# Attention tail: last query ahead of last value, a compact normaliser, queries normalised per token tile

**Profile.** One profiled execution on the slowest core, in us unless ns is written; L12 is line 12 of the kernel. 1 busy time (PEld: TensorE's weight loads), 2 busy tenths in 40 slices (PEclk: granted clock), 3 DMA queues, 4 the chain that ended last, 5 costly groups with the idle time before them and its releaser, 6 DMA issues.

```text
span 317.3 us, 4469 instructions; the slowest of 8 cores (314.2 to 317.3 us)
## 1 busy us (share of the span) xinstructions
PE 263.0 (83%) x1668; PEld 120.6 (38%) x1668; DVE 280.8 (88%) x390; ACT 246.2 (78%) x291; POOL 68.3 (22%) x74
## 2 busy tenths in 40 slices
PE   0220669779979998799999999898899999999974
PEld 0020423334434453354444443244344444444531
DVE  2599999997999999999995978994999999998965
ACT  4997889888899998499999969500698987879610
POOL 4050032000180007950000000025003033112243
PEclk9999967969999999799999999999999999999998
DMA  4999897000000001800000000000000000000003
GB/s 125 304 273 353 192 321 245 8 0 2 0 3 0 2 0 41 291 20 0 19 0 2 13 2 17 2 1 0 0 8 0 1 1 2 0 0 2 0 0 132
DMA packets 11269, 18.92 MB, mean 60 GB/s; under 512 B 1040, under 2 KB 3184, under 8 KB 11248
## 3 DMA queue, kind: packets, MB, share of 16 engines
q1 hardware_dynamic: 11248, 18.64, 18.9%
HBM read 17.59 MB, written 1.05 MB: 59 GB/s over the span
## 4 chain that ended last, share of the span: by engine, by line
DVE 37%; PE 27%; ACT 20%; issue 9%; POOL 3%; DMA 1%; DVEq 0%; SPq 0%; ACTq 0%; POOLq 0%
DVE leaves L690 15%; ACT leaves L504 14%; PE bank L1007 6%; PE bank L1009 6%; PE bank L1008 6%; PE bank L1206 4%; DVE ffn_words L732 2%; DVE stats L638 2%; POOL xh L400 2%; DVE w_split L673 2%; DVE bit_masks L684 2%; PE bank L1025 2%; DMA lut_f<-in_lut 1%; DVE w_split L989 1%; ACT w_split L471 1%
## 5 line engine op out<-in xcount | busy, mean ns | idle before, releaser
L504 ACT ACTIVATE leaves<-bit_masks,lut_s,lut_step 128x1024 f32<-128x1024 uint8 (+2 forms) x136 | 153.7, 1194 | 4.2 <-DVE bit_masks L684 3.2
L690 DVE COPY_PREDICATED leaves<-bit_masks,leaves 128x2048 f32<-128x2048 uint8 (+2 forms) x68 | 129.2, 1900 | 5.3 <-ACT leaves L504 3.9
L1007 PE MATMUL bank<-w_split,h_all 128*128 128x512 f16 x128 | 51.5, 403 | 2.9 <-DVE h_all L649 2.9
L1008 PE MATMUL bank<-w_split,h_all 128*128 128x512 f16 x128 | 51.5, 403 | 0.0
L1009 PE MATMUL bank<-w_split,h_all 128*128 128x512 f16 x128 | 51.3, 401 | 0.0
L1007 PE MATMUL bank<-h_all,ffn_words 128*128 128x512 f16 (+1 forms) x88 | 33.4, 379 | 0.8 <-DVE h_all L981 0.8
L1009 PE MATMUL bank<-h_all,ffn_words 128*128 128x512 f16 (+1 forms) x88 | 33.4, 379 | 0.0
L1008 PE MATMUL bank<-h_all,ffn_words 128*128 128x512 f16 (+1 forms) x88 | 33.4, 379 | 0.0
L420 POOL TENSOR_TENSOR w_split<-w_split 128x512 f16<-128x512 f32 (+1 forms) x11 | 18.4, 1675 | 68.4 <-ACT w_split L591 68.4
L392 POOL TENSOR_TENSOR rstd<-ve,half 128x4 f32<-128x4 f32 x4 | 7.1, 1776 | 96.3 <-DVE ve L645 96.3
L690 DVE COPY_PREDICATED leaves<-index_ring,leaves 128x1024 f32<-128x1024 uint8 (+2 forms) x17 | 22.5, 1324 | 0.7
(11 more groups left out here) (160 smaller groups left out, 426.6 us busy)
## 6 DMA issues: line engine op xcount, KB each, us to landing
ffn_words<-in_wmod SPq DMA_DIRECT2D x6, 1024.0 KB, 16.4
xg<-in_x SPq DMA_DIRECT2D x4, 1024.0 KB, 13.6
index_ring<-in_gu SPq DMA_DIRECT2D x10, 128.0 KB, 7.6
ffn_words<-in_kwT SPq DMA_DIRECT2D x1, 1024.0 KB, 13.9
ffn_words<-in_vwT SPq DMA_DIRECT2D x1, 1024.0 KB, 17.8
ffn_words<-in_qwT SPq DMA_DIRECT2D x1, 1024.0 KB, 15.2
xg<-in_owT SPq DMA_DIRECT2D x1, 1024.0 KB, 9.2
out<-xg SPq DMA_DIRECT2D x4, 256.0 KB, 2.2
```

Source lines behind the costliest of these rows:

```text
L504: act.activation(leaf[0:r, leaf_slot(u, k), 0:w * n], mask[0:r, u % 2, 0, 0:w * n], ACT.Identity, scale=lut_step[0:r, k:k + 1], bias=lut_s ...
L690: dve.copy_predicated(out[:, :, 0:w * n], on.to_broadcast([r, kept, w * n]), data[:, :, 0:w * n]).then_inc(picked, 1)
L1007: pe.matmul(dst, a_hi, b_hi, start=start, stop=False, skip_group_check=True)
L1008: pe.matmul(dst, a_hi, b_lo, start=False, stop=False, skip_group_check=True)
```

**Starting point.**

| what | value |
|---|---|
| time, median of 3 runs | 318.88 us (318.69 to 332.65) |
| the profiled execution's own time | 319.13 us |
| its span, slowest core (all: 314.2 to 317.3) | 317.3 us |
| PE, DVE, ACT, POOL busy | 83%, 88%, 78%, 22% of the span |
| the chain that ended last | DVE 37%, PE 27%, ACT 20%, issue 9% |
| granted TensorE clock, mean of this core | 0.964 |

**Reference program.**

```python
sa, ca, ga, sb, cb, gb = split(silu(c) @ wmod)          # ga, gb clamped away from 0
h = layernorm(x) * (1 + ca) + sa
qp, kp = elu(q) + 1, elu(k) + 1                         # q, k, v: projections of h, 16 heads of 32
kv = einsum('bhsd,bhse->bhde', kp, v)
z = einsum('bhsd,bhd->bhs', qp, kp.sum(axis=2))
attn = einsum('bhsd,bhde->bhse', qp, kv) / (z + 1e-6)
x = x + ga * (attn @ o_w.T + o_b)
h = layernorm(x) * (1 + cb) + sb
x = x + gb * (lut[down] @ (silu(lut[gate] @ h) * (lut[up] @ h)))
```

**Change tried.**

- The last query chunk and its activations go ahead of the last value tile.
- z is made for one tile of tokens in each strip of 32 rows (16 heads, two copies of each), 128 x 128 in all, where each strip held one chunk for 512 tokens. GpSimd writes its 0/1 pattern, and `COPIES` falls from 8 to 2. z is issued ahead of the transposes.
- The spread goes through a new `head_in` (16 heads to 512 channels), made on ScalarE, in 16 matmuls of 128 columns, and the first mean matmul comes ahead of it, the other three behind it.
- The queries are normalised by tiles of 128 tokens, all four chunks in one operation; the factor `ksq` moves into the gated mean.
- Filler matmuls ahead of the tail: 4 for 20. ScalarE's Silu warm-up comes behind the transposed mean. The lists of lookup counts are changed.

```diff
-COPIES = HEAD // PER_CHUNK
+COPIES = HEAD // HEADS
...
-WARM_MEAN, WARM_ROWS, WARM_GATE = 20, 7, 8
-HIGH_ON_ACT = [1, 1, 1, 1, 0, 0, 0, 1, 0, 1, 0, 1, 0, 1, 1, 0, 0]
-REST_ON_PE = [1, 1, 1, 1, 1, 1, 1, 0, 1, 0, 0, 1]
-DVE_PRE = [3, 4, 4, 8, 9, 11, 12, 12, 14]
-DVE_TILE = [15, 15, 15, 18, 19, 19, 21, 22, 23, 26, 26, 27, 29, 29, 29, 32, 32, 34, 34, 37, 40, 40, 40, 42, 43, 44, 48, 48, 48, 48, 49, 49]
-DVE_CHAIN = [50, 51, 51, 52, 53, 53, 53, 53]
-DVE_FFN = [54, 55, 58, 58, 62, 64, 64, 64, 67, 68, 69, 69, 75, 75, 75, 78, 78, 80, 80, 80, 85, 86]
-ACT_PRE = [11, 11, 18, 18, 26, 26, 30]
-ACT_TILE = [30, 30, 33, 34, 37, 37, 37, 42, 45, 48, 50, 51, 55, 56, 61, 61, 61, 63, 69, 69, 74, 74, 76, 78, 83, 86, 86, 86, 90, 91, 92, 92]
-ACT_CHAIN = [94, 94, 99, 99]
-ACT_FFN = [99, 99, 108, 108, 111, 111, 115, 118, 119, 120, 127, 127, 129, 130, 135, 138, 142, 142, 149, 149, 154, 154]
+WARM_MEAN, WARM_ROWS, WARM_GATE = 4, 7, 8
+HIGH_ON_ACT = [1, 1, 0, 1, 1, 0, 0, 0, 0, 0, 1, 1, 0, 0, 0, 1, 1]
+REST_ON_PE = [1, 1, 1, 1, 1, 1, 1, 0, 1, 0, 0, 0]
+DVE_PRE = [3, 4, 4, 5, 9, 11, 12, 13, 14]
+DVE_TILE = [14, 14, 16, 20, 20, 20, 21, 23, 23, 27, 27, 28, 29, 29, 29, 33, 33, 33, 33, 35, 37, 39, 39, 41, 42, 43, 45, 46, 46, 47, 49, 49]
+DVE_CHAIN = [49, 50, 51, 52, 52, 52, 53, 53]
+DVE_FFN = [55, 56, 57, 57, 61, 62, 63, 63, 65, 69, 69, 69, 73, 73, 74, 77, 77, 81, 82, 82, 86, 86]
+ACT_PRE = [10, 10, 19, 21, 24, 26, 31]
+ACT_TILE = [31, 31, 35, 35, 39, 39, 39, 42, 47, 49, 50, 54, 54, 60, 60, 61, 63, 63, 66, 68, 71, 74, 76, 76, 80, 81, 85, 86, 90, 90, 91, 96]
+ACT_CHAIN = [96, 96, 99, 100]
+ACT_FFN = [100, 104, 106, 106, 111, 111, 116, 116, 117, 118, 125, 126, 129, 133, 138, 142, 142, 142, 147, 148, 153, 154]
...
-        z_t = part(W, 6 * HID, F32, GROUP)
+        z_t = part(W, 6 * HID, F32, P)
...
-        head_out, head_in = sb("head_out", [P, P], F32), sb("head_in", [P, P], F32)
-        head_at = sb("head_at", [P, PER_CHUNK], F32)
+        head_out = sb("head_out", [P, P], F32)
+        head_in = kp[:, 0].rearrange("p (k n) -> p k n", k=KC)
+        head_at = sb("head_at", [P, HEADS], F32)
+        z_pick = mod_row[:, 0:KC * HEAD].rearrange("p (k n) -> p k n", k=KC)
...
+            pool.wait_ge(small_read, len(USES))
+            link(pool.memset(z_pick, 0.0))
+            for c in range(KC):
+                for i in range(PER_CHUNK):
+                    head = PER_CHUNK * c + i
+                    ins = pool.memset(z_pick[HEAD * i:HEAD * i + HEAD, c].rearrange("p (r h) -> p h r", r=COPIES)[:, head:head + 1], 1.0)
+            ins.then_inc(z_pick_ready, 1)
...
+                    if T == ALL_TILES - 1:
+                        q_acts(t)
...
-                    if g == OWN:
+                    if g == OWN and t < TILES - 1:
...
-            act.activation(c1(C_WARM), ct[:, 0:1], ACT.Silu)
+            act.wait_ge(head_at_ready, 1)
+            act.wait_ge(kv_done, ALL_TILES - 1)
+            act.activation(head_in.rearrange("p c (i e) -> p (c i) e", e=HEAD), head_at[:][:, :, None].to_broadcast([P, HEADS, HEAD]), ACT.Copy).then_inc(head_in_ready, 1)
             leaves_to(ACT_CHAIN[0])
+            act.wait_ge(z_done, 1)
+            act.activation(z_t, bank[2][:, 0:P], ACT.Copy, scale=float(COPIES), bias=COPIES * ATTN_EPS / SEQ).then_inc(z_read, 1)
+            leaves_to(ACT_CHAIN[1])
             act.wait_ge(attT_done, 1)
             act.activation(att_T.rearrange("p k n -> p (k n)"), bank[0][:], ACT.Copy).then_inc(attT_read, 1)
-            leaves_to(ACT_CHAIN[1])
-            act.wait_ge(z_done, 1)
-            act.activation(z_t, bank[2][:], ACT.Copy, scale=float(COPIES), bias=COPIES * ATTN_EPS / SEQ).then_inc(z_read, 1)
+            act.activation(c1(C_WARM), ct[:, 0:1], ACT.Silu)
...
-            link(dve.tensor_reduce(head_at[:], ident[:].rearrange("p (r i) -> p i r", i=PER_CHUNK), AX.X, ALU.add))
-            dve.tensor_copy(head_in[:].rearrange("p (i e) -> p i e", e=HEAD), head_at[:][:, :, None].to_broadcast([P, PER_CHUNK, HEAD])).then_inc(head_in_ready, 1)
+            link(dve.tensor_reduce(head_at[:], ident[:].rearrange("p (r h) -> p h r", h=HEADS), AX.X, ALU.add))
+            dve.sem_inc(head_at_ready, 1)
             for g in range(GROUPS):
                 for t in range(TILES):
                     T = TILES * g + t
@@ -928,12 +943,11 @@
             link(dve.tensor_copy(kv[:], kv_bank))
             link(dve.tensor_scalar(ksq[:], kv[:, :, HEAD], 1.0 / SEQ, None, ALU.mult))
-            qp_sum(TILES - 1)
-            own_rows = head_out[:].rearrange("p (i e) -> p e i", e=HEAD)[:, 0:1][:, None].to_broadcast([P, KC, COPIES, PER_CHUNK])
-            dve.tensor_tensor(zk[:].rearrange("p k (r i) -> p k r i", i=PER_CHUNK), own_rows,
-                              ksq[:][:, :, None, None].to_broadcast([P, KC, COPIES, PER_CHUNK]), ALU.mult).then_inc(zk_ready, 1)
+            dve.wait_ge(z_pick_ready, 1)
+            dve.tensor_tensor(zk[:], z_pick, ksq[:][:, :, None].to_broadcast([P, KC, HEAD]), ALU.mult).then_inc(zk_ready, 1)
             link(dve.tensor_scalar(krec[:], kv[:, :, HEAD], 1e-30, None, ALU.max))
             link(dve.reciprocal(krec[:], krec[:]))
+            qp_sum(TILES - 1)
             for c in range(KC):
                 sums = kv[:, c:c + 1, 0:HEAD].to_broadcast([P, PER_CHUNK, HEAD])
@@ -945,20 +959,23 @@
             def mean_gated(c):
                 dve.wait_ge(m_done, c + 1)
-                dve.tensor_tensor(m_sb[:, c], m_bank[c][:], ga_row[:], ALU.mult).then_inc(m_read, 1)
+                dve.scalar_tensor_tensor(m_sb[:, c], m_bank[c][:], ksq[:, c:c + 1], ga_row[:], ALU.mult, ALU.mult).then_inc(m_read, 1)
+
+            def normalised(t):
+                dve.wait_ge(spread_done, t + 1)
+                cut = qs[:, :, t * P:(t + 1) * P]
+                dve.tensor_tensor(cut, cut, spread_bank[t][:].rearrange("p (k n) -> p k n", k=KC), ALU.mult).then_inc(qn_done, 1)
             look_to(DVE_CHAIN[1])
             dve.wait_ge(z_read, 1)
             dve.reciprocal(z_t, z_t).then_inc(rec_done, 1)
             look_to(DVE_CHAIN[2])
             mean_gated(0)
-            mean_gated(1)
-            for c in range(KC):
-                if c >= 2:
-                    mean_gated(c)
-
-                dve.wait_ge(spread_done, c + 1)
-                dve.scalar_tensor_tensor(qs[:, c], qs[:, c], ksq[:, c:c + 1], spread_bank[c][:], ALU.mult, ALU.mult).then_inc(qn_done, 1)
+            normalised(0)
+            for c in range(1, KC):
+                mean_gated(c)
+            for t in range(1, TILES):
+                normalised(t)
             dve.wait_ge(xn_done, GROUPS * TILES)
             look_to(DVE_CHAIN[3])
@@ -1158,6 +1175,8 @@
                     for c in turned(g, t, 0):
                         xT(g + 1, c)
                     small_use(use_of(T))
+                    if T == ALL_TILES - 1:
+                        query(t)
                     if T >= 2:
                         value(T)
                     if T:
@@ -1167,42 +1186,47 @@
                             rest(g + 1, c)
                     for c in turned(g, t, 1):
                         xT(g + 1, c)
-                    if g == OWN:
+                    if g == OWN and t < TILES - 1:
                         query(t)
             key_values(ALL_TILES - 1)
             keep_busy(bank[3], WARM_MEAN)
-            pe.wait_ge(q_read, TILES - 1)
+            pe.wait_ge(zk_ready, 1)
+            pe.wait_ge(qp_done, KC)
+            for c in range(KC):
+                for t in range(TILES):
+                    last = pe.matmul(bank[2][HEAD * t:HEAD * t + HEAD, 0:P], zk[:, c], qs[:, c, t * P:(t + 1) * P], start=(c == 0), stop=(c == KC - 1),
+                                     tile_position=(0, HEAD * t), skip_group_check=True)
+            last.then_inc(z_done, 1)
             pe.wait_ge(att_done, 1)
             for c in range(KC):
                 last = pe.transpose(bank[0][:, c * P:(c + 1) * P], att[:, c], ident[:])
             last.then_inc(attT_done, 1)
-            pe.wait_ge(zk_ready, 1)
-            pe.wait_ge(qp_done, KC)
-            for c in range(KC):
-                last = pe.matmul(bank[2][HEAD * c:HEAD * c + HEAD], zk[:, c], qs[:, c], start=True, stop=True, tile_position=(0, HEAD * c), skip_group_check=True)
-            last.then_inc(z_done, 1)
             pe.wait_ge(attT_read, 1)
             pe.wait_ge(ow_in, 16)
             pe.wait_ge(small_read, len(USES))
-            for c in range(KC):
-
+            def mean_out(c):
                 pe.matmul(m_bank[c][:], att_T[:, c], ow[:, c], start=True, stop=True, skip_group_check=True).then_inc(m_done, 1)
-
+            mean_out(0)
             pe.wait_ge(head_in_ready, 1)
             pe.wait_ge(rec_done, 1)
             for c in range(KC):
-                rows = slice(HEAD * c, HEAD * c + HEAD)
-                pe.matmul(spread_bank[c][:], head_in[rows], z_t[rows], start=True, stop=True, tile_position=(HEAD * c, 0), skip_group_check=True).then_inc(spread_done, 1)
```

(13 more changed lines are left out.)

**Predicted.** One chain from the last key-value sums to the FFN's first operand was taken to bound the change: reciprocal done 197.9, spread 199.1, means 201.9, outputs 215.7, 2.0 us before the old end. Forecast 316.4 us, 313.5 to 319.5.

**Outcome.** Change in run time: +0.44%.

The changed kernel takes 319.88 us (median of 20 runs) against 318.53 us for the kernel before, run beside it: a ratio of 1.0044, 95% interval 1.0024 to 1.0064. It is slower, by a little and beyond the noise. The profiled execution took 321.39 us, with spans from 313.7 to 319.6 us over the cores, where the kernel before had 314.2 to 317.3. So the fastest core became a little faster, and the slowest, which is the metric, slower.

A forecast was written before the change was run, and what follows sets the result against it.

The forecast's parts named there:

- The sum for the restructured tail: From the last key-value sums to the output matmuls: reciprocal, spread, means and outputs end at 215.7, 2.0 us before the old end.
- give or take 1 us: The two casts moved off ScalarE and the new lookup counts may shift the time by 1 us either way.
- the other side: Fillers fall from 20 to 4; if three means and outputs, 16.5 us, run at lower clocks, 4 us are lost: 321 us.
- a reciprocal on a quarter of the columns: The z reciprocal on VectorE works on 128 columns in place of 512: about 0.85 us from 3.35, 2.5 us less.
- The order foreseen: On TensorE, three of the four means stand behind the spread, 2.8 us to 201.9, then unchanged output matmuls, 13.7 us.
- What the tail saves reaches the end: The FFN behind the tail keeps TensorE almost filled, longest listed wait 2.1 us, so the chain's saving should reach the end.
- a cast ahead of the z reciprocal: VectorE takes one more cast near the reciprocal, with a lookup select and masks; these fall beside other waits.
- The query order: The last query ahead of the last value makes the last key-value product wait for ScalarE, about 0.5 us.

**Why the prediction was wrong.**

The forecast was 316.4 us, 2.1 us faster than the kernel run beside it; the changed kernel took 319.88 us against 318.53, ratio 1.0044 (1.0024 to 1.0064). The sum for the restructured tail held, with a gain somewhat too small. What failed is what was put beside it as small: the lists of lookup counts, said to "give or take 1 us", took 2.4 to 2.8 us, and the loss from fewer filler matmuls, left out of the sum as "the other side", came and took 1.2 to 1.8 us.

Two figures of the prediction don't follow from its own working. Its sum takes 2.0 us off 318.88 us, which is 316.9 us and not 316.4; and the 4 us lost on the other side lead from 316.4 us to 320.4 and not 321. With either the measured time lies about 3 us or more above the forecast.

- *The last residual add was predicted 2.0 us earlier, led by a reciprocal on a quarter of the columns.* Right for the tail itself. The reciprocal fell from 3.35 to 0.95 us (0.85 was forecast), and where TensorE kept its clock the stretch from the copy of the key-value sums to the last residual add fell from 26.92 to 24.28 us, 2.6 us. The order foreseen, three means behind the spread and then the output matmuls, is what the trace shows. With the old lists and 12 fillers the kernel with the new tail took 315.85 us, 2.7 us faster than the kernel before (ratio 0.9918, 0.9900 to 0.9936); in that run the tail was another 0.5 us shorter.
- *What the tail saves reaches the end.* Right: from the last residual add to the end it takes 99.4 to 99.6 us before and after, on all cores but one.
- *The lists may give or take 1 us.* This is the larger of the two failures, a term mis-sized. In one direction they took 2.4 to 2.8 us: putting the old lists back cut the time from 318.21 to 315.85 us with 12 fillers, and from 319.88 to 317.06 us with 4. The counts put a pair of selects, 3.81 us, ahead of work on VectorE that TensorE waits for: it idled 2.0 us for the second norm's maximum in a stretch where the kernel before has no wait of 0.5 us or more, and the copy of the key-value sums came 1.49 us behind the last product's start, where it comes 0.59 us behind with the old lists put back. Together these are the whole of the 2.9 us by which the median core copied its sums later (191.8 us with the new lists, 188.9 with the old, 12 fillers in both). Moving only the one pair of selects ahead of the maximum did not help (319.25 against 318.21 us): the wait came back one tile later, 2.35 us long. A further 0.5 us went into a cast ahead of the z reciprocal, which the prediction said would fall beside other waits.
- *Fewer fillers may let the clock fall and cost 4 us, told as the other side and put at nothing in the sum.* It happened, at a smaller price. TensorE idled 2.04 us behind four fillers, and on four of eight cores the granted clock was at 0.50 of full speed, 1.2 GHz, for a part of the tail, which then took 26.4 to 27.2 us in place of 24.3. In the profiled execution the two cores that were last into the tail were among them, so the slowest core paid the full 2.9 us; in others it may pay less, and the executions that the ratio compares spread from 317.53 to 321.51 us. With 12 fillers alone they lay within 317.76 to 318.61 us, the median 1.67 us lower (the ratio to the kernel before went from 1.0044 to 0.9988, 1.8 us), with all eight tails at 24.3 us. The cause is the count and not the new tail: the kernel before with 4 fillers came out 2.9 us slower, ratio 1.0090 (1.0056 to 1.0125), with 4.04 us idle and a lower clock in all eight tails. The Trainium skill (TensorE: Matmul & The Clock Gate, Part 1: The HAM clock gate) says that a clock gate follows how busy the array has lately been and has a half and a full rate; the traces agree, with z at 1.93 us on a core whose granted clock was 0.50 then and 1.08 us on one at 1.00, in one execution. With the old lists and 4 fillers the idle time was 1.15 us and no tail of the profiled execution lost its clock, so the two losses are not independent: the late lists lengthen the idle time too. That kernel was still 1.2 us slower than with 12 fillers; whether its other executions lost the clock in the tail or in the last 10 us, where four cores of the profiled one did, stays open.
- *The query order delays the head by 0.5 us.* The wait is there, 0.48 us for the last value copy, but with the order put back the sums were copied no earlier (188.93 against 188.89 us), for VectorE was still at its selects. The time did not change (ratio 0.9922 against 0.9918).

So the main cause of the small loss is this: a tail that gains 2.7 us, less 2.4 to 2.8 us for lists that make VectorE late in front of it and inside it, less 1.2 to 1.8 us for fillers cut too far. As 2.7 − 2.4 − 1.7 = −1.4 us this leads from the kernel before over the measured kernels between to the changed one, so it must come to the 1.35 us measured and is no check of its own; how much belongs to which of the two depends on the order in which they are put back.

What could have told it in advance: the kernel before showed TensorE without a wait of 0.5 us for the last 50 us ahead of the tail, so a select put ahead of a value that TensorE needs had no wait there to hide in. The prediction gave the lists a flat 1 us either way and did not look at what stands directly behind each entry.

**What to carry to other kernels.**

When a change frees TensorE from waiting in one place and cuts filler work beside it, count the longest idle stretch that is left and judge it on the slowest core: a clock that falls on half of the cores costs its full price whenever one of the late cores is hit. Lists that say how much background work goes where are part of the change: price each entry by what stands right behind it on that engine, above all short operations that release a saturated engine. And when one bad entry is mended, look where the wait goes next before counting the gain.

**What the runs showed of the hardware.**

With the same idle time of 2.03 to 2.08 us ahead of the same matmuls, four cores kept the full clock and four lost it, in one execution; at 0.3 us and at 1.15 us none of eight did, and at 4.04 us, in the kernel before with 4 fillers, all eight. A lost clock made a tail of 24.3 us longer by 2.2 to 2.9 us.

A loss early in the program need not reach the end. On its slowest core the changed kernel idled 3.57 us near 95 us and then ran at a clock of 0.50, and its median core was 5.2 us behind at the 5th key-value product; but at the 9th it was only 0.8 us behind (136.4 against 135.6), what it had been behind at the first. In between the slowest core of the kernel before idled 2.77 us, near 128 us, and had a dip of the clock of its own; the changed kernel had neither there.
